# Normalisations with one spread per chunk and double ones in one pass, and another order of the first work in the delta layer and the mixtures

**Trace summary.** One profiled execution on the slowest core, in us unless ns is written; L12 is line 12 of the kernel. 1 busy time (PEld: TensorE's weight loads), 2 busy tenths in 40 slices (PEclk: granted clock), 3 DMA queues, 4 the chain that ended last, 5 costly groups with the idle time before them and its releaser, 6 DMA issues. The chain is left out here.

```text
span 2841.1 us, 35239 instructions
## 1 busy us (share of the span) xinstructions
PE 2370.4 (83%) x12778; PEld 1655.3 (58%) x12778; DVE 1292.8 (46%) x2332; ACT 825.3 (29%) x1581; POOL 614.0 (22%) x750
## 2 busy tenths in 40 slices
PE   4999879747876778699968977899888997599996
PEld 3444444525554656599866755555556675466664
DVE  4777520446563566577333234444423553422222
ACT  1555512123331322343123322332323222122221
POOL 4011000233332134433102651000011100122222
PEclk7999989769888689699968987999977997699998
DMA  3000000010000312100030240000000003411113
GB/s 78 1 1 1 1 30 0 20 9 1 1 1 1 87 36 63 44 1 1 1 117 14 87 120 16 1 1 1 1 11 25 1 1 123 177 34 34 32 29 108
DMA packets 49257, 93.05 MB, mean 33 GB/s; under 512 B 18210, under 2 KB 33582, under 8 KB 47312
## 3 DMA queue, kind: packets, MB, share of 16 engines
q1 hardware_dynamic: 30120, 55.52, 6.0%
q0 software_dynamic: 15728, 26.42, 3.5%
q10 hardware_dynamic: 3256, 9.00, 1.0%
HBM read 68.13 MB, written 22.78 MB: 32 GB/s over the span
## 5 line engine op out<-in xcount | busy, mean ns | idle before, releaser
L598 PE MATMUL m_ps<-m_w,m_xt 128*128 (+1 forms) x744 | 293.4, 535 | 0.4 <-issue 0.4
L953 DVE TENSOR_TENSOR m_hid<-m_act_g,m_ps 128x229 f32<-128x229 f32 (+1 forms) x168 | 64.6, 384 | 364.5 <-ACT m_act_g L768 364.5
L598 PEld LDWEIGHTS m_ps<-m_w,m_xt 128*128 128x128 f32 (+1 forms) x744 | 134.8, 192 | 101.5 <-issue 86.3
L632 PE MATMUL m_ps<-m_w,m_ht 114*128 (+2 forms) x744 | 178.9, 381 | 2.1 <-ACT m_y L789 1.5
L3028 DVE TENSOR_REDUCE ta_mx<-ta_ps_s 128x2 f32<-128x1024 f32 x128 | 150.7, 1219 | 49.1 <-PE ta_ps_s L2871 49.0
L1751 PE MATMUL sb_ps<-sb_uh,s_abc 128*128 128x276 f32 x768 | 152.5, 295 | 6.1 <-POOL sb_ul L1857 5.9
L705 POOL DMA_INDIRECT s_y<-m_y,m_slot x84 | 83.0, 988 | 291.0 <-ACT m_y L789 291.0
L2986 ACT ACTIVATE ta_pt<-ta_ps_s 128x1024 f32<-128x1024 f32 x128 | 124.6, 1023 | 67.1 <-PE ta_ps_s L2887 66.3
L632 PEld LDWEIGHTS m_ps<-m_w,m_ht 114*128 114x128 f32 (+2 forms) x744 | 132.9, 190 | 18.4 <-issue 3.4
L1751 PEld LDWEIGHTS sb_ps<-sb_uh,s_abc 128*128 128x128 f32 x768 | 124.2, 192 | 7.6 <-POOL sb_ul L1857 3.9
L768 ACT ACTIVATE m_act_g<-m_ps 128x229 f32<-128x229 f32 (+2 forms) x186 | 65.6, 353 | 193.6 <-PE m_ps L598 193.6
(11 more groups left out here) (754 smaller groups left out, 5257.8 us busy)
## 6 DMA issues: line engine op xcount, KB each, us to landing
m_w<-in_m_w SPq DMA_DIRECT2D x8, 2144.0 KB
m_w<-in_m_w SPq DMA_DIRECT2D x1, 5120.0 KB
f_w<-in_f_w SPq DMA_DIRECT2D x27, 128.0 KB
tx_w<-in_L_txt_w SPq DMA_DIRECT2D x2, 1024.0 KB
s_rows<-f_rows SPq DMA_DIRECT2D x2, 1008.0 KB
s_extra<-f_zero SPq DMA_DIRECT2D x1, 2016.0 KB
s_rows<-m_rows ACTq DMA_DIRECT2D x6, 336.0 KB
s_rows<-g_xn ACTq DMA_DIRECT2D x6, 336.0 KB
```

What stands on the lines that cost most here:

```text
L598: mm = nc.tensor.matmul(ps[0:n, u_bank(q, c), 0:2 * (f1 - f0)], xt[q % 2][:, k, 0:n], both[:, :, k, f0:f1], start=(k == 0), stop=(k == KD ...
L632: mm = nc.tensor.matmul(ps[0:n, Y_BANK, 0:D], ht[q % 2][0:FT[f], f, 0:n], of[0:FT[f], f * D:(f + 1) * D], start=(f == 0), stop=(f == NF - 1))
L953: v.tensor_tensor(hid[q % 2][:, f0:f1], act_g[q % len(act_g)][:, f0:f1], ps[:, u_bank(q, c), f1 - f0:2 * (f1 - f0)], ALU.mult).then_inc(hi ...
```

**Starting point.**

| | before |
|---|---|
| median of three runs | 2829.29 us (2825.2 to 2835.98) |
| profiled execution, own time | 2842.91 us |
| its span in the trace | 2841.1 us |
| mean granted TensorE clock | 0.873 |
| PE / PEld busy | 2370.4 / 1655.3 us |
| DVE / ACT / POOL busy | 1292.8 / 825.3 / 614.0 us |

**Computes.**

```python
def _layernorm(x):            # no gamma, no beta, eps 1e-5
    return (x - mean(x)) / sqrt(var(x) + 1e-5)

h = concat(tokens, text_block(x_txt))               # text block: two LN with gamma, beta
h = h + delta_layer(_layernorm(h))                  # ends in an LN with gamma, beta of (input + output)
h = h + selected_ffn(_layernorm(h))
h = h + gated_scan(_layernorm(h))                   # its first step: a second LN with gamma, beta
h = h + mixture(_layernorm(h))                      # top 2 of 8 experts and a shared one
h = h + query_attention(_layernorm(h))
h = h + tanh(_layernorm(h) @ W1 @ W2 @ W3 + b)
h = h + full_attention(_layernorm(h))               # its first step: x * rsqrt(mean(x^2) + 1e-6) * g
h = h + mixture(_layernorm(h))                      # top 2 of 8 experts
```

**Modification.**

`LayerNorm` lays the inverse deviations of a chunk out on a diagonal (POOL: identity times the column), so that one matmul per chunk spreads them. The mean-square-only mode is gone. A `second` normalisation is folded into the first: for a centred x of variance v, the second one's factor is the root of a linear function of v, so both factors come from one variance. All loops are unrolled and staggered over chunks, ScalarE loads the root's table ahead, and POOL does gamma and beta.

```diff
@@ class LayerNorm
-        for i in range(self.n):
-            if i + 2 < self.n:
-                variance(i + 2)
-            pe.wait_ge(self.rstd_ready, i + 1)
-            for t in range(self.tiles):
-                one = self.rstd[0:self.tile, i, t:t + 1].to_broadcast([self.tile, P])
-                mm = nc.tensor.matmul(self.ps[:, i, t * self.tile:(t + 1) * self.tile], one,
-                                      self.ident[0:self.tile, 0:self.tile], start=True, stop=True)
-            mm.then_inc(self.spread, 1)
+        def spread(i, n):
+            return mm_(self.ps[:, i, 0:self.w], self.avg[0:r, :], self.diag[0:r, i % 2, n, :], start=True, stop=True)
+
+        for i in range(self.n + 4):
+            if i < self.n:
+                variance(i)
+            n = i - 3
+            if 0 <= n < self.n:
+                pe.wait_ge(self.laid_out, n + 1)
+                if self.second is not None:
+                    pe.wait_ge(self.laid_out_2, n + 1)
+                    spread(n, 1).then_inc(self.spread_2, 1)
+                else:
+                    spread(n, 0).then_inc(self.spread, 1)
+            n = i - 4
+            if self.second is not None and n >= 0:
+                pe.wait_ge(self.scaled_2, n + 1)
+                spread(n, 0).then_inc(self.spread, 1)
...
+    def gpsimd(self, nc, pool, landed=()):
+        r = self.tile
+        for i in range(self.n + 6):
+            if i < self.n:
+                pool.wait_ge(self.squared, i + 1)
+                nc.gpsimd.tensor_tensor(self.at(self.sq, 0, i), self.at(self.sq, 0, i), self.at(self.sq, 1, i),
+                                        ALU.add).then_inc(self.sq_summed, 1)
+            n = i - 3
+            if 0 <= n < self.n:
+                pool.wait_ge(self.rstd_ready, n + 1)
+                if n >= 2:
+                    pool.wait_ge(self.spread, n - 1)
...
+                nc.gpsimd.tensor_tensor(to, eye, by, ALU.mult).then_inc(self.laid_out, 1)
+            n = i - 6
+            if n >= 0:
+                self.affine(nc, pool, n, landed)
+
+    def affine(self, nc, pool, n, landed):
...
+            for k in range(KD):
+                last = nc.gpsimd.tensor_scalar(self.final(k, n), self.at(self.out, k, n), self.gamma[:, k:k + 1],
+                                               self.beta[:, k:k + 1], ALU.mult, ALU.add)
+            last.then_inc(self.normed, 1)
+        if self.second is not None and self.second[3] is not None:
+            pool.wait_ge(self.scaled_2, n + 1)
+            for k in range(KD):
+                to = self.at(self.second[0], k, n)
+                nc.gpsimd.tensor_scalar(to, to, self.second[3][:, k:k + 1], None, ALU.add)
...
+        ac.activation(self.warm[:], self.eps[:, 0:1], ACT.Sqrt)
...
+                if self.second is not None:
+                    e, col = self.second[1], 2 if self.second[1] == 1.0e-5 else 3
+                    ac.activation(self.rstd[0:r, n, 1, :], v, ACT.Sqrt, scale=(1.0 + e) / 65536,
+                                  bias=self.eps[0:r, col:col + 1])
...
+                for t in range(self.tiles):
+                    last = ac.activation(self.diag[0:r, n % 2, 1, t * r:(t + 1) * r], self.ident[0:r, 0:r],
+                                         ACT.Identity, scale=self.rstd[0:r, n, 1, t:t + 1])
+                last.then_inc(self.laid_out_2, 1)
...
+                for k in range(KD):
+                    last = ve.scalar_tensor_tensor(self.at(to, k, n), self.at(self.out, k, n), gamma[:, k:k + 1],
+                                                   self.ps[:, n, 0:self.w], ALU.mult, ALU.mult)
+                last.then_inc(self.scaled_2, 1)
+            n = i - 5 if self.second is not None else i - 4
+            if 0 <= n < self.n:
+                dve.wait_ge(self.spread, n + 1)
+                ve.tensor_tensor(self.all(self.out, n), self.all(self.out, n), bank2(self.ps, n, KD, self.w),
+                                 ALU.mult).then_inc(self.scaled if self.gamma is not None else self.normed, 1)
@@ mixture
-            sp.dma_start(w_r[:], dram[w_router]).then_inc(landed, 16)
+            sp.dma_start(w_r[:], dram[w_router]).then_inc(w_landed_r, 16)
...
-            pe.wait_ge(landed, 16 * n_loads)
+            for t in range(6):
+                turn_rows(t)
+            pe.wait_ge(w_landed_r, 16)
...
+            statistics(0)
+            dve.wait_ge(w_landed_r, 16)
             dve.wait_ge(col_mean, 1)
@@ ScanWeights (the split of Wa and Wc, of n = 1 and 3, goes from POOL to VectorE)
-        for n in which:
+        for n in which[::2]:
@@ gated_scan
-                (norm_b[:], dram["L1_attn_beta"]), (conv_w[:], dram["L1_attn_conv_w"])), weights=w, which=(0, 1))
-            layer_norm(g, "s1o", g.xn, xg, norm_g, norm_b, weights=w, which=(2, 3))
+                (norm_b[:], dram["L1_attn_beta"]), (conv_w[:], dram["L1_attn_conv_w"])), weights=w, which=(0, 1, 2, 3),
+                second=(xg, 1.0e-5, norm_g, norm_b))
@@ full attention
-            (self.rope[:], g.dram["c_rope"])))
-        layer_norm(g, "a3r", g.xn, self.x, self.vec[:, 0, :], None, rms=True)
+            (self.rope[:], g.dram["c_rope"])),
+            second=(self.x, 1.0e-6, self.vec[:, 0, :], None))
@@ delta_net, sync
-                sp.wait_ge(prepared, 3)
+                sp.wait_ge(w_cleared, 1)
@@ delta_net, gpsimd
-                for h in range(H):
-                    for j in range(J):
-                        gp.dma_start(sel_b[:, h, j * CS:(j + 1) * CS],
-                                     dram["c_pick"][:, h * J + j, 0:CS]).then_inc(sel_landed, 16)
...
-                gp.memset(xb[:], 0.0).then_inc(prepared, 1)
-                gp.memset(qz[:], 0.0)
-                gp.memset(sbd[:], 0.0).then_inc(prepared, 1)
-                pool.wait_ge(prepared, 3)
+                gp.memset(xb[:], 0.0).then_inc(x_cleared, 1)
+                pool.wait_ge(x_cleared, 1)
...
                 copy_x(0)
+                gp.dma_start(sel_b[:].rearrange("p h (j t) -> p (h j) t", j=J),
+                             dram["c_pick"][:, :, 0:CS]).then_inc(sel_landed, 16)
+                for to, of in ((0, CS), (CS, 0)):
+                    gp.dma_start(sel_g[to:to + CS].rearrange("p m (h d) -> p (m h) d", d=DH),
+                                 dram["c_pick"][of:of + CS, 0:H, 0:DH]).then_inc(sel_landed, 16)
+                for m in range(KD):
+                    for j in range(J):
+                        rows = dram["c_pick"][:, m * H:(m + 1) * H, 0:DH].rearrange("p (h j) d -> p j h d", j=J)
+                        gp.dma_start(sel_p[:, m, j, :].rearrange("p (h d) -> p h d", d=DH),
+                                     rows[:, j]).then_inc(sel_landed, 16)
+                gp.memset(qz[:], 0.0).then_inc(x_cleared, 1)
+                gp.memset(sbd[:], 0.0).then_inc(x_cleared, 1)
+                pool.wait_ge(x_cleared, 3)
@@ delta_net, tensor
-                pe.wait_ge(prepared, 3)
-                pe.wait_ge(sel_landed, 16 * (HJ + 2 * KD + KD * J))
                 pe.wait_ge(bmg_landed, 48)
...
+                        pe.wait_ge(sel_landed, 16 * (1 + 2 + KD * J))
@@ delta_net, vector (the clearing of w_bmg goes from last to first)
+                ve.memset(w_bmg[:], 0.0).then_inc(w_cleared, 1)
                 ve.memset(hl_b[:].bitcast(F32), 0.0)
...
-                dve.wait_ge(prepared, 3)
+                dve.wait_ge(prepared, 1)
```

More of the change, by code:

```diff
@@ L117, with __init__ @@
 class LayerNorm:
-    def __init__(self, sc, tag, src, out, avg, ident, eps, ps, gamma=None, beta=None, rms=False,
-                 chunks=CH, width=CN, final=None):
+    def __init__(self, sc, tag, src, out, g, ps, gamma=None, beta=None, chunks=CH, width=CN, final=None,
+                 second=None, add_to=None):
         self.n, self.w = chunks, width
@@ L130, in __init__ @@
         self.final = final or (lambda k, i: self.at(self.out, k, i))
-        self.src, self.out, self.avg, self.ident, self.ps = src, out, avg, ident, ps
-        self.eps, self.gamma, self.beta, self.rms = eps, gamma, beta, rms
+        self.src, self.out, self.avg, self.ident, self.ps, self.eps = src, out, g.avg, g.ident, ps, g.eps
+        self.gamma, self.beta, self.second, self.add_to = gamma, beta, second, add_to
+        self.sets = 1 if second is None else 2
         self.sq = sc.sb(tag + "_sq", [P, KD, chunks * width])
-        self.rstd = sc.sb(tag + "_rstd", [P, chunks, self.tiles])
+        self.rstd = sc.sb(tag + "_rstd", [P, chunks, self.sets, self.tiles])
+        self.diag = sc.sb(tag + "_diag", [P, 2, self.sets, width])
+        self.warm = sc.sb(tag + "_warm", [P, 1])
         self.mean_ready = sc.sem(tag + "_mean_ready")
@@ L146, in at @@
     def at(self, t, k, i):
-        return t[:, k, bass.ds(i * self.w, self.w)]
-    def of_chunk(self, i):
-        return self.rstd[0:self.tile, bass.ds(i, 1), :].rearrange("p a t -> p (a t)")
+        return t[:, k, i * self.w:(i + 1) * self.w]
     def all(self, t, i):
```

(139 more changed lines are left out.)

35 lines of the change are left out of this document (18 added, 17 removed).

**Effect.** Faster: a run takes 1.2% less time than it did.

| | before | after |
|---|---|---|
| median | 2832.51 us (2825.2 to 2835.98, 4 runs) | 2799.27 us (2797.95 to 2803.03, 4 runs) |
| ratio, 95% interval | | 0.9878 [0.9849, 0.9906] |
| span of the profiled execution | 2841.1 us | 2798.5 us |
| granted TensorE clock, mean | 0.873 | 0.88 |
| PE / PEld busy | 2370.4 / 1655.3 us | 2334.9 / 1578.3 us |

The kernel is 33 us faster; 83 were forecast, from 2829 to 2746 us. The profiled spans differ by 42.6 us, because the profiled execution of before lies 10 us above its median.

What follows compares the result with a forecast made beforehand. Where one engine's chain sets the pace without overlap, TensorE in normalisations, savings were 11 + 12 + 15 + 26 + 21 + 10 = 95 us. With 12 us held back, 83 us took 2829 to 2746 us, between 2722 and 2775.

Steps and rivals of the forecast that it cites:

- One spread over 366 columns should cost what one mean does, 0.85 us: In a normalisation on TensorE: one spread per chunk costs 10.22/12, or 0.85 us, against 1.62 us for six small matmuls.
- TensorE then ends near 23 us: In a normalisation: 10.2 us of means plus 6 x 2.1 us; a stage takes 24 us instead of 27.
- The one ahead of the scan: 26 us less: Double normalisation ahead of the scan, 67 us: one pass, then four weight splits, about 42 us, 26 us less.
- Ahead of the full attention: 15 us less: Double normalisation ahead of the full attention, 48 us: one pass with six more spreads and scaling tail, about 33 us.
- The four plain normalisations: 11 us less: Four plain normalisations: TensorE's cheaper spreads shorten their stages, 11 us counted in all.
- The last normalisation of the delta layer and the two of the text block: 12 us less: POOL's gamma and beta and an earlier variance chain give 6 us in the delta layer, 3 us in each text one.
- The delta layer's steady loop starts 21 us earlier: Delta layer's start: input copied first, TensorE starts near 566 us; features follow VectorE's clearings, ending near 575.4 us.
- The mixtures: 5 us each: Start of each mixture: turns begin without the 6.46 us wait for the last table, 5 us each, 10 us.
- The 12 us held back: Whole kernel: 12 us reserved for POOL's new products colliding with VectorE and a lower granted clock without idle stretches.
- The way named to end slower: POOL's diagonals, gamma and beta pace all normalisations; delta gain lost behind POOL's selectors: 2850 us; slower by over 0.5%: 0.02.

**Why the prediction was wrong.**

The time was forecast at 2746 us, 2722 to 2775; it was 2799.27 us. The direction was right, and so were the parts on the delta layer and the mixtures; the part on the normalisations was not.

**The main cause of the outcome: the diagonals cost far more than their single spread saves, and the staggered order stalls the variance chain; together these two take back 54 us.** What was gained, 33 us, is nearly all from the new order in the delta layer and the mixtures, which alone gave 27. With both causes undone (each chunk's inverses spread by small products with the identity again, all chunks centred, squared and added first) and everything else of the change kept (one pass for the double normalisations, unrolled loops, the root's table ahead, gamma and beta on POOL), the kernel took 2745.5 us. The stages with a normalisation are then 66 us shorter than before, where 64 were forecast; in the changed kernel they are 4 us shorter. The forecast treated the diagonals and the order as free. That 2745.5 us is almost the forecast time is partly chance, since the query attention's core was 12.7 us longer than before in that kernel's trace.

- *"One spread over 366 columns should cost what one mean does, 0.85 us"*, where the old spread had cost 1.62 us: the first failing step, the saving of 0.77 us per chunk. The two prices belong to different clocks. Busy time by stretch, before, ahead of the full attention: the means, one old spread, two old spreads (columns: stretch, its length, busy time and number of PE, PEld, DVE, ACT and POOL, granted clock, DMA share, GB/s):

```profile
2152.50:2162.70 10.20, 10.18 (x26) 6.12 (x27) 4.59 (x5) 3.26 (x4) 3.09 (x4) 0.74 0.52 174
2167.10:2168.00 0.90, 0.90 (x11) 0.90 (x10) 0.00 (x0) 0.27 (x1) 0.00 (x0) 1.00 0.00 0
2193.00:2195.80 2.80, 2.80 (x13) 2.63 (x13) 2.01 (x5) 0.26 (x1) 0.00 (x0) 0.50 0.00 0
```

  TensorE in the last two of these, before:

```profile
2167.10 0.91 PE L181 MATMUL a3n_ps<-g_ident,a3n_ln_rstd 122*128 122x122 f32 x6
...
2193.01 2.90 PE L181 MATMUL a3r_ps<-g_ident,a3r_ln_rstd 122*128 122x122 f32 x12
```

  A single spread in the changed kernel, at a granted clock of 1.00:

```profile
544.62 0.86 PE L173 MATMUL dnn_ps<-dnn_ln_diag,g_avg 122*128 122x366 f32 x2
```

  At 0.50, which is the lower level of 1.2 GHz, two single spreads took 2.81 us. So a spread saves 0.05 us at either level: 0.86 against 0.91, and 1.40 against 1.45. Most spreads run at the lower level. Ahead of the three matrices, after, the means are in the first stretch and most spreads in the third:

```profile
2047.90:2057.00 9.10, 9.09 (x26) 5.50 (x26) 3.67 (x4) 4.72 (x6) 3.38 (x4) 0.83 0.31 88
2057.00:2065.00 8.00, 3.90 (x29) 3.14 (x28) 3.08 (x6) 2.34 (x6) 3.54 (x5) 0.77 0.00 0
2065.00:2075.00 10.00, 8.94 (x21) 4.89 (x21) 4.20 (x8) 0.53 (x2) 3.53 (x5) 0.50 0.00 0
```

  The Trainium skill, TensorE: Matmul & The Clock Gate, "What's actually happening", says that the clock depends on how busy the array has been lately; the trace agrees in that the low level here stands behind a stretch with 3.90 us busy in 8.
- *"TensorE then ends near 23 us"*: the second failing step. It summed TensorE's work and left out who feeds it. The diagonal is one more hop, from the inverse to POOL (0.80 us) to TensorE, and in the double normalisations POOL may write it only once the spread of two chunks earlier is done: the pair of spreads waits 1.00 us for POOL, three times in each of the two. With the diagonals alone undone the kernel took 2766.0 us, 33 less. With the staggered order undone first it took 2781.9 us, and undoing the diagonals as well gave 36 more. With ScalarE laying out the diagonals in place of POOL (and all chunks centred, squared and added first) the time fell from 2781.9 to 2769.3 us, while TensorE waited 1.12 us for ScalarE in place of POOL. So some 13 of the 36 us came with freeing POOL's queue (17 if each kernel is taken from its own runs of before). The other 24 or so are the hop itself and what it then holds up on ScalarE; how they divide was not tried.
- *The staggered order* was taken to run smoothly. On VectorE the centring of chunk 4 stands behind the inverse of chunk 0, which needs a variance that TensorE forms only after all twelve means: TensorE idled 1.18 and 2.93 us ahead of the three matrices, where it had idled 2.56 before. Centring, squaring and adding all chunks first gave 17 us, and 20 us once the diagonals were gone.
- *"The one ahead of the scan: 26 us less"*: 8.4 us in the changed kernel, 25.4 with diagonals and stagger undone. POOL, after, ahead of the scan:

```profile
1148.92 0.80 POOL L206 TENSOR_TENSOR s1n_ln_diag<-g_ident,s1n_ln_rstd 122x366 f32<-122x366 f32 x1 [0.65 <-PE s1n_ps L173]
1149.69 12.99 POOL L224 TENSOR_SCALAR s_xg<-s_xg,s_norm_b 128x366 f32<-128x366 f32 x8
1162.65 4.49 POOL L1679 TENSOR_TENSOR s_w_in<-s1m_raw_in,s_w_in 128x2048 fp32r<-128x2048 f32 x1
1167.11 4.49 POOL L1679 TENSOR_TENSOR s_abc<-s1m_raw,s_abc 128x2048 fp32r<-128x2048 f32 x1
```

  and VectorE's two splits:

```profile
1154.69 4.64 DVE L1685 TENSOR_TENSOR s_abc<-s1m_raw,s_abc 128x2048 fp32r<-128x2048 f32 x2
```

  The diagonals ran until 1150 us, then eight additions of beta took 12.99 us and two splits 9 us, while VectorE sat idle for the last 12.63 us. Moving gamma and beta to VectorE made this stage 6.3 us shorter and the kernel no faster (2799.4 us): one of VectorE's pairs of additions then took 9.32 us beside POOL's splits. The Trainium skill, GPSIMD Engine Reference, "Elementwise — side-by-side cycle accounting", gives 4497 ns for a `tensor_tensor` addition of 2048 float32 on POOL and 2293 ns on VectorE; the splits are subtractions of that size, and the trace agrees, 4.49 us each on POOL and 4.64 us for two on VectorE.
- *"Ahead of the full attention: 15 us less"*: 10.0 us; 19.5 with both causes undone. Of either number 2.6 us is the granted clock of the means (10.22 us before, 7.62 in both kernels).
- *"The four plain normalisations: 11 us less"*: their four stages became 12 us longer. Ahead of the query attention alone it was 8.3 us, since POOL's preparation of weights, which ran during the normalisation, now came behind the last diagonal, and ScalarE idled 10.24 us until it was done. With both causes undone the four are 12.4 us shorter.
- *"The last normalisation of the delta layer and the two of the text block: 12 us less"*: 2.4 us longer. POOL's products by gamma and beta are not what did it: with them on VectorE the three stages changed by no more than 0.2 us each. With both causes undone the three are 9.1 us shorter.
- *"The delta layer's steady loop starts 21 us earlier"*: right. The first feature starts at 573.88 us in place of 598.31, right behind VectorE's last clearing, as argued, and the layer's core is 19.5 us shorter. *"The mixtures: 5 us each"*: 7.1 and 4.3 us. The new order alone took the kernel from 2833.1 to 2806.1 us, 27 us, against 31 forecast.
- *The 12 us held back* for POOL's products beside VectorE and for the clock were far too little. The way named to end slower, POOL's diagonals several times longer beside VectorE and the pace of all normalisations, was near in its place but not in its mechanism: every diagonal of six chunks took 0.79 to 0.80 us. It was the added step and the queue that cost, not a slower product. The mean granted clock did not fall but rose, from 0.873 to 0.88.

**What to carry to other kernels.**

A product of an idle engine is not free when it lies between two steps of the engine that sets the pace: count the hop, and what is queued behind it on the idle engine. When a loop is staggered across engines, check for each engine that nothing early in the pipeline stands behind something that waits for its late part. Compare two prices of TensorE only at one granted clock, that of the stretch where the work will run. Here 0.85 us from the means set against 1.62 us from the spreads promised a saving of 0.77 us; at one clock it was 0.05.

**What the runs showed of the hardware beside this.**

- The query attention's core varied with the granted clock. With the small products' spread and all chunks centred, squared and added first it took 345.2 us, against 332.5 before and 329.8 after, with the same instructions. Busy time by stretch in this core, before (columns: stretch, its length, busy time and number of PE, PEld, DVE, ACT and POOL, granted clock, DMA share, GB/s):

```profile
1757.00:2068.00 311.00, 275.40 (x1602) 169.19 (x1603) 143.80 (x290) 90.89 (x138) 11.38 (x12) 0.97 0.00 1
```

  and in that kernel:

```profile
1678.00:2006.00 328.00, 292.12 (x1607) 177.11 (x1606) 145.26 (x292) 92.42 (x145) 11.38 (x12) 0.92 0.00 1
```

  The clock is 0.92 against 0.97, which is what the longer busy time of TensorE goes with. Whether the change made the chip grant less is not shown: there is one trace of each kernel, and executions of the kernel before differ among themselves, from 2833.24 us at a mean clock of 0.875 to 2852.87 us at 0.868.
- VectorE's `tensor_scalar` from on-chip memory to on-chip memory stood still while POOL ran `tensor_tensor`: with gamma and beta on VectorE, 9.32 us for a pair of additions that takes 0.73 alone, over two POOL instructions of 4.52 and 4.60 us. The kernel before has the same ahead of the scan, one pair in 8.82 us where the others take 0.85:

```profile
1183.64 9.07 POOL L1629 TENSOR_TENSOR s_abc<-s1m_raw,s_abc 128x2048 fp32r<-128x2048 f32 x2 [7.64 <-ACT s_abc L1623]
1184.09 8.82 DVE L229 TENSOR_SCALAR s_xg<-s_xg,s_norm_g,s_norm_b  x2
```

  The Trainium skill, Trainium Architecture — The Big Picture, "What this means for kernel authors", calls the port pair that VectorE and POOL share an exclusive lock; the trace agrees.
- POOL's `tensor_scalar` over 128x366 took 0.65 us with two operations and 1.2 us with one, both in the changed kernel. No run tells why.

```profile
914.46 1.30 POOL L217 TENSOR_SCALAR g_xn<-g_xn,dn_vec 128x366 f32<-128x366 f32 x2
...
1142.08 2.42 POOL L224 TENSOR_SCALAR s_xg<-s_xg,s_norm_b 128x366 f32<-128x366 f32 x2
```
